# Attention: where the scores of the step two on stand in TensorE's step

**Profile.** The page is one execution under the profiler, slowest core; times in us unless marked ns, Lnnn a source line. Parts: engine busy times, 40 slices in busy tenths (PEclk is TensorE's granted clock), DMA queues, the critical chain, the costliest instruction groups (busy, mean ns, idle before and its releaser), DMA issues. The chain is left out here.

```text
span 3606.7 us, 61906 instructions
## 1 busy us (share of the span) xinstructions
PE 3249.9 (90%) x20776; PEld 2101.1 (58%) x20776; DVE 2154.7 (60%) x5248; ACT 2125.7 (59%) x4147; POOL 1290.7 (36%) x1772
## 2 busy tenths in 40 slices
PE   7996999999999999999999996663699999999992
PEld 4553444545454454544545444553588888888882
DVE  5676888888888888888888883664011111111115
ACT  3555988888888898888989882110222322232231
POOL 3334444444444444444444440345222222222221
PEclk9998999999999999999999998775899999999996
DMA  6666223333232333323233314432466666666666
GB/s 203 212 212 195 58 65 75 71 82 79 62 80 64 93 70 76 79 62 90 62 84 71 75 48 140 139 108 80 174 200 209 211 197 201 211 211 198 199 205 208
DMA packets 287199, 465.22 MB, mean 129 GB/s; under 512 B 58642, under 2 KB 195732, under 8 KB 268210
## 3 DMA queue, kind: packets, MB, share of 16 engines
q1 hardware_dynamic: 250418, 409.82, 38.0%
q0 software_dynamic: 25728, 34.82, 4.5%
q10 hardware_dynamic: 10752, 16.78, 1.2%
HBM read 316.38 MB, written 144.45 MB: 128 GB/s over the span
## 5 line engine op out<-in xcount | busy, mean ns | idle before, releaser
L833 DVE CUSTOM_DVE_ANT_0 tot<-sc,gbias 128x1024 f32<-128x1024 f32 x1024 | 1239.4, 1210 | 27.2 <-POOL gbias L691 26.5
L691 POOL TENSOR_SCALAR gbias<-slab_a,gs 128x484 f32<-128x484 f32 x1024 | 683.3, 669 | 954.2 <-DVE negm L833 931.3
L887 ACT ACTIVATE probs<-tot,negm 128x640 f32<-128x640 f32 (+2 forms) x1024 | 766.3, 748 | 67.6 <-DVE negm L833 65.7
L733 PE MATMUL sc<-ks,qs 120*128 120x512 bf16 x2048 | 618.9, 383 | 56.9 <-DVE negm L833 39.2
L1437 ACT ACTIVATE f_hid<-f_ph,f_w_up 128x256 f32<-128x256 f32 (+1 forms) x584 | 268.0, 459 | 680.1 <-PE f_ph L1396 675.1
L896 ACT ACTIVATE far_t<-fb 128x512 f32<-128x512 f32 x1013 | 574.4, 567 | 91.5 <-PE fb L773 81.5
L845 DVE COPY near_t<-pb 128x256 f32<-128x256 f32 (+1 forms) x1024 | 397.8, 388 | 212.3 <-PE pb L754 205.5
L1396 PE MATMUL f_ph<-f_xt,f_w_up 128*128 128x256 f32 (+1 forms) x2336 | 485.7, 366 | 12.1 <-DMA f_w_up<-in_w_up 11.2
L906 ACT ACTIVATE near_t<-pa 128x256 f32<-128x256 f32 (+1 forms) x1024 | 448.1, 438 | 72.2 <-PE pa L745 57.7
L1408 PE MATMUL f_py<-f_w_down,f_hid 128*128 128x256 f32 x2176 | 481.6, 379 | 0.0
L745 PEld LDWEIGHTS pa<-ident,probs 128*128 128x128 f32 x2560 | 328.6, 141 | 240.8 <-issue 95.1
(11 more groups left out here) (188 smaller groups left out, 2995.2 us busy)
## 6 DMA issues: line engine op xcount, KB each, us to landing
f_w_down<-in_w_down SPq DMA_DIRECT2D x73, 1152.0 KB, 5.3
f_w_up<-in_w_up SPq DMA_DIRECT2D x73, 1028.0 KB, 7.9
xg_d<-fill SPq DMA_DIRECT2D x113, 260.0 KB, 2.6
ks<-k_d SPq DMA_DIRECT2D x192, 128.0 KB, 4.3
qs<-q_d SPq DMA_DIRECT2D x384, 64.0 KB
v_d<-vt SPq DMA_DIRECT2D x16, 1024.0 KB, 6.1
vs<-v_d SPq DMA_DIRECT2D x32, 512.0 KB, 4.5
rcb<-rc_d SPq DMA_DIRECT2D x64, 256.0 KB
```

Of the source, the lines that this page charges most:

```text
L691: pool.tensor_scalar(gbias[x % NG][:, SIDE:SIDE + BAND], slab[:, hh, :], gs[u % 2][:, i, hh:hh + 1], 1.0, ALU.mult, ALU.mult).then_inc(gbi ...
L733: mm = pe.matmul(sc[:, x % 2, c * 512:(c + 1) * 512], qs[u % 2][0:120, hh, i * P:(i + 1) * P], ks[u % 2][0:120, hh, c * 512:(c + 1) * 512] ...
L833: dve.tensor_tensor_reduce(tot[x % 2][:], sc[:, x % 2, :], gbias[x % NG][:, w:w + N], -1.0, 3.0e38, ALU.add, ALU.min, negm[h % 2][:, c:c + ...
L887: act.activation(probs[x % 2][:, 0:hi - lo], tot[x % 2][:, lo:hi], ACT.Exp, bias=negm[h % 2][:, c:c + 1], scale=-1.0).then_inc(near_done, 1)
```

**Starting point.**

| | before |
|---|---|
| time, median of 3 runs | 3609.08 us (3602.49 to 3622.74) |
| profiled execution: time / span | 3608.48 / 3606.7 us |
| TensorE matmuls busy | 3249.9 us (90%) |
| VectorE busy | 2154.7 us (60%) |
| ScalarE busy | 2125.7 us (59%) |
| GpSimd busy | 1290.7 us (36%) |

**Reference program.**

```python
q, k, v = (split_heads(hidden_states @ W.T + b) for W, b in ...)   # 8 x 16 heads x 1024 x 16
gate_out = gate_a * (gate_b * gru_const - 1.0) + 2.0
gated_bias = gate_out * pos_bias[None]                             # 8 x 16 x 1024 x 1024
scores = jnp.einsum('bhid,bhjd->bhij', q, k) * scale + gated_bias
attn = jax.nn.softmax(scores, axis=-1)
out = jnp.einsum('bhij,bhjd->bhid', attn, v)
...
x = _layernorm(x + out.reshape(B, N, E) @ Wo.T + bo)
x = _layernorm(x + ffn(x))
```

**Modification.** In each of TensorE's steps the call that computes the scores of step x+2 moves from the front of the step to behind the turns and the piece of the weighted sum, ahead of the far scores. The two calls ahead of the loop, all other engines and all waits are as they were.

```diff
             scores(0)
             scores(1)
             for x in range(NX + NR + AV_AT + NR):
-                if x + 2 < NX:
-                    scores(x + 2)
                 if 1 <= x <= NX:
                     turn(x - 1)
                 h, m = (x - NR - AV_AT) // NR, (x - NR - AV_AT) % NR
                 for n in range(AV_N):
                     if 0 <= h < NH and AV_STEP[n] == m:
                         weigh(h, n)
+                if x + 2 < NX:
+                    scores(x + 2)
                 h, t = (x - NR - FAR_AT) // NR, (x - NR - FAR_AT) % NR
                 if 0 <= h < NH:
                     far(h, t)
```

**Outcome.** New time over old: 1.0338, so slower.

The changed kernel takes 3732.46 us (median of 10 runs, 3722.01 to 3737.34) against 3608.88 us, a ratio of 1.0338 (95% interval 1.032 to 1.0356). The profiled span is 3732.4 us, 126 us longer than before; the granted clock is 0.946 of full speed over the whole run in both. The forecast was 3637 us.

The account below looks back on a forecast made before the run. The prediction took TensorE, busy 389 of 400 us in the attention stage, as the tightest engine. It summed 3609 + 28 (lost cover) - 5 (turned block earlier) + 5 (weight loads) = 3637 us, range 3606 to 3670 us.

Parts of the forecast that it names:

- The step that failed: VectorE, attention: scores asked for two steps ahead, so leaving them some 1.2 us later uses slack only; no cost counted.
- The step that held: TensorE's wait for ScalarE's copy, once per half batch: 0.44 us of score work inside it, x 64 = 28 us lost.
- A gain of 5 us: ScalarE finds the turned block earlier; of its 31.0 us of waits in a 1100 us window, 5 us come back.
- the way to 3590 us: Rival: ScalarE runs ahead, the 0.61 us stop shrinks, TensorE's waits for scores vanish; about 3590 us; faster by over 0.5%: 0.11.
- A cost of 5 us: On TensorE a turn follows short far matmuls, whose time may not cover its weight load: 5 us more, a guess.
- the tightest engine: Attention stage: TensorE busy 389 of 400 us, against 346 for VectorE and 353 for ScalarE.

**Why the prediction was wrong.**

The prediction said slower and gave a reason that is real, but it put 3637 us where 3732 us were measured, because it took the larger part of the cost for free.

**The step that failed: "VectorE should not suffer: scores are asked for two steps ahead, so leaving them some 1.2 us later in the step uses slack only."** VectorE does suffer. Its idle time ahead of the maxima rose from 27 to 341 us; it lost 202 us of idle time ahead of its copies in exchange, so 112 us are new. The main cause of the loss is a chain that the new order closes over two steps: the scores of step x+2 release its maximum, VectorE copies the turned block `pb` out only behind that maximum, TensorE's second half of the turn two steps on waits for the copy, and the piece of the weighed sum and the next scores stand behind that turn in program order. In the kernel before, the same chain has three steps to go round.

In the trace the chain takes 3.51 us from scores to scores, with a weighed piece of 0.78 us inside (1404.60 to 1405.38). From turn to turn these two steps took 3.07 us on average before and 3.46 us after. With the scores moved ahead of that piece and still behind the turns, the kernel took 3647.9 us, a rise of 42 us over the kernel before on the same chip instead of the changed kernel's 124 us: this one exchange is worth 81 us. With it the time from the first half of the turn to the second fell by about 1.1 us a half, some 70 us over 64 halves, so most of the 81 us is TensorE waiting for the copy of `pb`. More than half of that (0.94 to 0.31 us) lies in a single step of the 16, where VectorE also spends 1.05 us on scaling the weighed sums.

With the scores put last in the step, behind the far scores, the kernel took 3774.7 us. There TensorE's work follows in the same order as in the kernel before and can fill the same waits; only each block's scores come one step later. So a shorter lead alone costs 169 us, and the slack that the prediction counted on wasn't there.

**What I had not done.** The slack was judged as lead in steps, not as a loop. Before, scores of step x+2 stood ahead of turn x-1; after, they stand behind it and its weighed piece, and those wait for a copy that follows the maximum of step x. The loop can be added up: maximum and copy about 1.6 us, turn and scores and their latencies about 1.1 us, and a weighed piece of up to 1.0 us, against two steps of 3.6 us on average, and down to 3.1 us where one of the two has no piece. Most of these times stand in the trace of the kernel before; that from scores to maximum is taken from the trace after.

**The step that held: the lost cover at the step where ScalarE copies the weighed sums out.** The scores used to run on TensorE while the turn there waited for ScalarE's copy of `pa`, and that was put at 28 us. With ScalarE's copy of the sums moved behind its copy of `pa`, the changed kernel took 3692.3 us, 37 us less of a rise. In the kernel before, where the scores still cover the wait, the same edit brought 9 us (3602.1 to 3593.3), so 28 us are the cover. With the scores right behind the turns it brought 34 us (3611.0 us), which gives 25.

**The sum's small terms.** A gain of 5 us was counted because ScalarE finds the turned block earlier. Its waits for that block did vanish (0.2 us left of 72.2 over the run), but no run shows any of it coming back as time, and the way to 3590 us that rested on it didn't come about. A cost of 5 us was guessed for weight loads that short far matmuls don't cover. No run takes that apart. What the traces show in its place is another small wait: with the scores right behind the turns and ScalarE's two copies exchanged, the kernel (3611.0 us) is still 18 us slower than the kernel before with the copies exchanged (3593.3 us). Behind four of the five steps without a weighed piece, the turn begins 0.28 to 0.38 us after the far scores instead of 0.17 to 0.23 us, some 0.15 us after ScalarE's copy of `pa` ends. That looks like smaller cover lost in the same way; no experiment separates it.

**Busy shares said little.** TensorE was called the tightest engine because it is busy for 389 of 400 us. After a change that made a step 7% longer on average it still reads 383 of 400.

Another place for the second half of the turn, behind the weighed piece, took 3732.1 us. It ended the waits ahead of the maxima (44.1 us idle in a window of 1100 us, against 186.3 us), but made VectorE's copies of `pb` wait 130.0 us and the near exponentials 120.2 us for that late half of the turn. The loop by itself had foretold 3650 to 3690 us here. One lateness was exchanged for another, so this run doesn't support the loop, and what it refutes is only that taking the piece out of the loop is enough.

**What to carry to other kernels.**

When work moves behind a wait in an in-order queue, follow the result around through the other engines until it comes back to the same queue, and add up that loop over as many steps as it spans; a lead of two steps is worth only what is left of it. Look first at the step where one of the engines in the loop has extra work. Long work that nobody waits for soon, such as the weighed sums here, belongs behind the instruction that feeds the next engine. What fills a wait in front of an operation can be worth its full time, as it was here. Where the named releaser of a wait was done long ago, look for an offset that stays the same: 0.73 us from scores to maximum gave the true one. Then check the idle time too, as the same offset also occurs where hardly anything waits.

**What the runs showed that was not expected.**

- The maxima start 0.73 to 0.74 us after the first of two score matmuls starts, where they wait for them; two steps later the same.
- The order of ScalarE's two copies, once in 16 steps, moves the whole kernel by 37 us in the changed kernel and by 9 us in the kernel before.
- Putting the same groups of TensorE's work in the same order, with each block's scores one step later, costs 169 us.
- The matmul busy share barely shows waits: the slowest order (3774.7 us) still has 372.42 us of 400 busy in the attention, against 389.67 for the one of 3647.9 us.
